# Turning an expert's gathered rows: by a transposing DMA, or by TensorE and VectorE

## What was changed

The transposing DMAs are gone. The plain DMAs now fetch whole rows (784 bytes) into `xg`. TensorE turns them block by block (128 rows, three transposes each, seven blocks) into the two PSUM banks of the attention scores, and VectorE copies each block to `xgt`. This is done in four groups (`NX`), of two blocks but for the last, behind slots 7 to 10 of the step before; for the first expert, ahead of its step. `choose` reads the four words at their new places.

```diff
-                wait(sp, "f1d", NQ * (n - 1))
-                for hf in range(2):
-                    wait(sp, f"xtd{hf}", 16 * n)
-                    r0 = n * CAP + hf * HALF
-                    sp.dma_start(xgt[:, place, :, hf * HALF:(hf + 1) * HALF], xg_d[r0:r0 + HALF, 0:D].bitcast(F16),
-                                 transpose=True).then_inc(S[f"xtd{hf}"], 16)
                 wait(sp, "xld", 32 * n)
+                wait(sp, "gtp", NX * (n - 1))
                 wait(sp, "sel", 4 * (n - 1))
-                sp.dma_start(xg[:, place, 0:FB, :], xg_d[n * CAP:n * CAP + FB * P, D:ROW].rearrange("(b p) n -> p b n", p=P)).then_inc(S["xld"], 16)
-                sp.dma_start(xg[0:CAP - FB * P, place, FB, :], xg_d[n * CAP + FB * P:(n + 1) * CAP, D:ROW]).then_inc(S["xld"], 16)
+                sp.dma_start(xg[:, place, 0:FB, :], xg_d[bass.ds(n * CAP, FB * P), :].rearrange("(b p) n -> p b n", p=P)).then_inc(S["xld"], 16)
+                sp.dma_start(xg[0:CAP - FB * P, place, FB, :], xg_d[bass.ds(n * CAP + FB * P, CAP - FB * P), :]).then_inc(S["xld"], 16)
...
         def m_pe(pe, t, par, prep, one, two):
+            def rows_t(q):
+
+                if q == 0:
+                    wait(pe, "xld", 32 * (t + 2))
+                wait(pe, "gte", NX * (t + 1) + q - 1)
+                for b in range(2 * q, min(2 * q + 2, NB)):
+                    for c in range(3):
+                        o = xtb[q % 2][:, ((b % 2) * 3 + c) * P:((b % 2) * 3 + c) * P + BLK[b]]
+                        mm = pe.transpose(o, xg[0:BLK[b], 1 - par, b, c * DH:(c + 1) * DH].bitcast(F16), ident[0:BLK[b], 0:BLK[b]])
+                mm.then_inc(S["gtp"], 1)
+
             if one:
                 wait(pe, "w1hd", 3 * (t + 1))
                 wait(pe, "w1ld", 2 * (t + 1))
+                wait(pe, "gte", NX * (t + 1))
             for q in range(NQ):
                 if one:
                     hf, m = divmod(q, 6)
-                    if m == 0:
-                        wait(pe, f"xtd{hf}", 16 * (t + 1))
                     wait(pe, "gld", NQ * t + q - 2)
...
+                if prep and PREP0 <= q < PREP0 + NX:
+                    rows_t(q - PREP0)
...
         def m_dve(v, ch, t, par, prep, one, two):
+            def rows_e(q):
+                wait(v, "gtp", NX * (t + 1) + q + 1)
+                for b in range(2 * q, min(2 * q + 2, NB)):
+                    i = v.tensor_copy(xgt[:, 1 - par, :, b * P:b * P + BLK[b]],
+                                      xtb[q % 2][:, (b % 2) * 3 * P:((b % 2) * 3 + 3) * P].rearrange("p (c n) -> p c n", c=3)[:, :, 0:BLK[b]])
+                i.then_inc(S["gte"], 1)
+
...
+            if prep and not one:
+                for q in range(NX):
+                    rows_e(q)
             for q in range(NQ):
...
                 if q - 1 in F2AT and (one, two)[F2AT[q - 1][0]]:
                     second(*F2AT[q - 1])
+                if prep and one and PREP0 <= q < PREP0 + NX:
+                    rows_e(q - PREP0)
...
-        xg = sb("xg", [P, 2, NB, ROW - D], I32)
+        xg = sb("xg", [P, 2, NB, ROW], I32)
...
+        xtb = [b[:, :].bitcast(F16) for b in sps]
+        NX = (NB + 1) // 2
...
+        PREP0 = 7
```

More of the change, by code:

```diff
@@ L584, in build @@
         S = {n: sem(n) for n in names}
-        names = "mchain w1d w2d b2d xld sel xtd0 xtd1 w1hd w1ld w2hd w2ld f1d gld hhd hld f2d b2h b2l y2d add".split()
+        names = "mchain w1d w2d b2d xld sel gtp gte w1hd w1ld w2hd w2ld f1d gld hhd hld f2d b2h b2l y2d add".split()
         S.update({n: sem("m_" + n) for n in names})
@@ L1870, in choose @@
                 x_ = xg[:, par]
-                wt = [x_[:, :, WC - D + z].bitcast(F32) for z in range(2)]
+                wt = [x_[:, :, WC + z].bitcast(F32) for z in range(2)]
                 fixed(v)
@@ L1875, in choose @@
                     for z, op in ((0, ALU.is_equal), (1, ALU.not_equal)):
-                        ch.done(v.scalar_tensor_tensor(wsel[r, par, z, b], x_[r, b, EC - D].bitcast(F32), iota8[r, bass.ds(t, 1)],
+                        ch.done(v.scalar_tensor_tensor(wsel[r, par, z, b], x_[r, b, EC].bitcast(F32), iota8[r, bass.ds(t, 1)],
                                                        wt[z][r, b], op, ALU.mult))
-                    v.tensor_copy(tok[r, par, b, 0], x_[r, b, TC - D]).then_inc(S["sel"], 1)
+                    v.tensor_copy(tok[r, par, b, 0], x_[r, b, TC]).then_inc(S["sel"], 1)
                 ch.here(v)
```

## What the kernel has to compute

```python
logits = x @ Wr                                   # x = layernorm(h)
topk_p, topk_i = jax.lax.top_k(softmax(logits), 2)
capacity = int(4608 / 8 * 1.5)                    # 864 rows for one expert
hidden = gelu(einsum('bsd,edh->bseh', x, w1) + b1)     # 192 -> 768
expert_out = einsum('bseh,ehd->bsed', hidden, w2) + b2 # 768 -> 192
h = h + einsum('bse,bsed->bsd', cw, expert_out)
```

## Where the time went without the edit

| what | value |
|---|---|
| median of three runs | 812.09 us |
| the profiled execution: its own time, its span | 812.66 us, 810.8 us |
| busy: TensorE, VectorE, ScalarE, GpSimd | 88%, 78%, 72%, 63% |
| steps of the experts, from the first matmul on `xgt` to the end | 615.0 to 810.8 us |
| TensorE busy, 660 to 680 us, granted clock | 19.14 of 20 us, 1.00 |
| VectorE and ScalarE busy, same stretch | 12.21 and 15.63 us |
| granted clock 611 to 615, 615 to 620, 620 to 630 us | 0.50, 0.50, 0.97 |
| transposing DMAs issued in steps 1 to 3 at | 631.99, 655.06, 678.13 us |

### One profiled run, no edit

How to read it: one execution, slowest core, us unless ns; L and a number is a source line. 1 busy time by engine, 2 the same in 40 slices (tenths; PEclk the granted TensorE clock), 3 DMA queues, 4 the chain that set the end, 5 groups by cost and what they waited for, 6 DMA issues and landing times. The chain is left out here.

```text
span 810.8 us, 25048 instructions
## 1 busy us (share of the span) xinstructions
PE 716.7 (88%) x9371; PEld 597.5 (74%) x9371; DVE 630.5 (78%) x1792; ACT 586.7 (72%) x1383; POOL 507.7 (63%) x612
## 2 busy tenths in 40 slices
PE   3599489999999999999999999988606999999994
PEld 3599367888888888888888888876503777777774
DVE  6883378899999999999999999998662555566651
ACT  1876268888888888788888888776345766767760
POOL 7846525566577877778777877866650444544455
PEclk9799799999999999999999999998856999999998
DMA  9944113111111212121211213410007776666533
GB/s 285 241 131 90 50 60 107 36 39 31 23 46 52 57 27 55 50 55 47 52 50 48 61 33 105 123 42 10 23 10 156 147 149 129 102 134 128 83 34 34
DMA packets 118280, 63.58 MB, mean 78 GB/s; under 512 B 76206, under 2 KB 112795, under 8 KB 117904
## 3 DMA queue, kind: packets, MB, share of 16 engines
q1 hardware_dynamic: 106896, 51.24, 25.9%
q0 software_dynamic: 11264, 10.74, 7.9%
HBM read 34.29 MB, written 24.15 MB: 72 GB/s over the span
## 5 line engine op out<-in xcount | busy, mean ns | idle before, releaser
L1606 POOL TENSOR_TENSOR pl<-p,ph 128x384 f16<-128x384 f32 x144 | 130.8, 915 | 52.6 <-ACT ph L1448 51.6
L1917 POOL DMA_INDIRECT out<-y,tok x56 | 89.2, 1593 | 106.7 <-DVE y L1890 100.9
L1430 ACT ACTIVATE p<-sps,nm 128x144 f32<-128x144 f32 (+1 forms) x432 | 129.0, 390 | 18.8 <-DVE nm L922 16.6
L1898 DVE TENSOR_TENSOR h<-g,h 128x432 f16<-128x432 f32 x96 | 58.4, 608 | 85.3 <-ACT h L1859 85.0
L686 PE MATMUL pj<-xt,wqkvh 128*128 128x256 f16 x648 | 107.5, 275 | 4.4 <-DVE qk L960 3.0
L1655 POOL DMA_INDIRECT xg_d<-rows,sli x64 | 66.1, 1033 | 44.3 <-DVE sli L1250 31.2
L932 DVE COPY pt<-ptp 128x896 f16<-128x896 f16 (+1 forms) x144 | 86.5, 606 | 0.9 <-PE ptp L748 0.2
L922 DVE TENSOR_REDUCE nm<-sps 128x3 f32<-128x432 f32 (+1 forms) x144 | 81.7, 589 | 4.8 <-PE sps L732 4.5
L686 PE MATMUL pj<-xt,wqkvl 128*128 128x256 f16 x432 | 83.0, 274 | 0.0
L960 DVE SCALAR_TENSOR_TENSOR qk<-pj,qk 128x512 f16<-128x512 f32 x108 | 72.1, 681 | 13.1 <-ACT qk L1413 13.1
L1413 ACT ACTIVATE qk<-pj 128x512 f16<-128x512 f32 x108 | 64.9, 625 | 22.6 <-PE pj L686 22.5
(11 more groups left out here) (248 smaller groups left out, 2359.5 us busy)
## 6 DMA issues: line engine op xcount, KB each, us to landing
stage<-in_L_ffn_w SPq DMA_DIRECT2D x16, 384.0 KB, 6.0
xg_d<-zbuf SPq DMA_DIRECT2D x8, 588.0 KB, 5.9
stage<-in_L_ffn_w SPq DMA_DIRECT2D x8, 576.0 KB, 5.5
out<-h SPq DMA_DIRECT2D x36, 96.0 KB
vi<-vimg_d SPq DMA_DIRECT2D x192, 16.2 KB
hin<-in_txt SPq DMA_DIRECT2D x16, 192.0 KB, 2.8
hres<-in_txt SPq DMA_DIRECT2D x16, 192.0 KB, 3.0
stage<-in_L_ffn_w SPq DMA_DIRECT2D x16, 192.0 KB, 6.0
```

The source lines that it names most:

```text
L1430: i = a.activation(p32[:, u % 2, r, lo:SEQ], sps[u % 2][:, r * SEQ + lo:(r + 1) * SEQ], ACT.Exp, bias=nm[:, u % 2, r:r + 1])
L1606: g.tensor_tensor(pl[:, u % 2, :, :], p32[:, u % 2, :, IT:SEQ], ph[:, u % 2, :, :], ALU.subtract).then_inc(S["pll"], 1)
L1917: g.indirect_dma_start(out, bass.IndirectOffsetOnAxis(ap=tok[0:n, 1 - par, u, :], axis=0), y2[0:n, 1 - par, u, :], None, compute_op=ALU.ad ...
```

## A guess before measuring

It took TensorE to bound the expert steps (busy 19.14 of 20 us), with a DMA ending the wait at their start. 812.1 + 4.8 (start) + 3.6 (steps) = 820.5 us, range 816.0 to 824.5.

## Measured

Change in run time: +1.1%.

The changed kernel took 820.48 us (median of four runs, 820.3 to 820.84); the kernel before took 812.09 us beside it (811.2 to 812.66). The ratio is 1.0106, interval 1.0092 to 1.012: 8.4 us slower. The profiled execution of the changed kernel spans 817.7 us, a little less than any of the seven other executions on record (818.1 to 819.3 us).

A forecast was written before the change was run, and what follows sets the result against it.

The forecast's parts named there:

- the first load: Ahead of the expert steps: the plain load of all the first expert's rows, 677 KB, was taken to land in 5.9 us.
- The start: Before the first matmul: plain load and turning move it from 615.01 to 620.3, 5.3 us later; plus 4.8 us after clock give-back.
- The turning: Ahead of the first matmul: four groups of transposes and copies through two banks were to take about 3.3 us.
- The clock: At the start: the transposes use up part of the low clock the first matmuls had, giving back only 0.5 us.
- ScalarE's part: In step 0: behind the first matmuls ScalarE sets the pace, so only 0.5 us of the clock's gain was given back.
- Step 0: In the first expert's step: it was to lose some 0.6 us, part of the plus 3.6 us for the steps.
- The steady steps: Six later steps: 1.15 us of transposes each, 0.65 us falling into the wait before slot 9, so 0.5 us lost each.

## Afterwards

### Why the prediction was right, and which of its terms were off

The forecast was 820.5 us, and the kernel took 820.48 us against 812.09 before. The direction, the causes and the size held. Two terms of the sum were off, in opposite directions: the first load was priced 1.2 us too high and the transposes of the first step 0.4 us too low. And 0.8 us of the measured loss has no place in the traces, so that the total was met so closely is in part luck.

In this part a step is the work on one expert (0 to 7), and a slot one twelfth of it: a first-product block, in seven of the twelve followed by a second-product block.

**The main cause.** The transposing DMA held up no engine on the path after the first expert: in the kernel before, the only wait of TensorE for it was the one at the start. The change took that free work and put it at two places: in series between the first load and the first matmul, and into the steps, where TensorE sets the time. With the turning by TensorE and VectorE for the first expert alone, the kernel took 817.07 us (4.2 us over the kernel before on that chip); with it for all experts but the first, 818.24 us (5.3 us over). From the issue of the first load to the last matmul of the second product these two are 3.8 and 4.1 us longer than before, and the whole change 7.6 us.

**The start.** Forecast: the first matmul moves by 5.3 us (a plain load of 5.9 us, then a turning of 3.3 us, against 3.9 us). Measured: it moves by 4.2 us. The turning was right, 3.38 us. The load was the mis-sized term: 4.69 us to the first transpose. The forecast had priced it by the weights' load of 576 KB (5.5 us) and a little more for size (677 KB in thousands of bytes; 661.5 KB, 588.0 and 73.5, as the list of DMA issues counts). That one is issued together with four loads of 384 and 192 KB; the rows' load had only a small one beside it. That this is the reason was not tried. The Trainium skill says under "Advanced Engine Details and Errata", X-Bar Transpose (TRN2), that transposing DMAs are as fast as regular ones. The traces agree only roughly: at the median a transposing DMA of half an expert's rows (324 KB) landed in 3.7 us, a plain one of 588 KB in 4.2 us.

**The clock.** Forecast: 0.5 us comes back, because the transposes use up part of the low clock, and no more, because behind them ScalarE sets the pace of step 0. Measured: the granted clock was 0.50 (1.2 GHz) during the transposes and for two slots of the first product instead of three, so the third slot took 1.08 us where it had taken 1.80. By the end of step 0, 0.42 us was left of it. That is the difference to a kernel with the same transposes in step 0 and the transposing DMA kept for the first expert, whose third slot took 1.79 us and whose step 0 took 19.39 us against 18.97. TensorE lost 0.15 us in a wait for ScalarE and 0.12 us in one for VectorE's copies. So the term was right, and so was ScalarE's part in it. How much the third slot gains is not steady: in the four other kernels that begin in the same way, one trace of each, it took 1.21, 1.53, 1.55 and 1.59 us. Whether that differs by kernel or by execution stays open.

**Step 0.** Forecast: its transposes cost "some 0.6" us, for which no reason was given. Measured: 0.99 us, which is 19.39 us against 18.40 where only the transposes inside step 0 were added and the clock stayed as before. Nearly all of their 1.15 us is paid there: TensorE had no such gap to put them in as it has in the later steps. Start, clock and step 0 together were forecast at 5.4 us and measured at 4.74 (4.17 - 0.42 + 0.99).

**The steady steps.** Forecast: 1.15 us of transposes in a step, 0.65 us of which fall into TensorE's wait ahead of slot 9, so 0.5 us a step. Measured: steps of 23.54 us against 23.07, that is 0.47 us, and that wait down from 5.0 to 0.9 us over the steps. The wait is one for VectorE, which had still to weight an earlier block. That the place does this, and not the missing DMAs, was shown by moving the turning ahead of slot 4: the wait was back at 5.1 us, a step was 24.21 us, and the kernel took 824.56 us. That the transposes are what is paid for, and not the copies, was shown by doubling each: with each copy made twice a step was 23.6 us (820.37 us in all), with each transpose made twice 24.33 us (825.09 us in all).

**The rest.** 0.8 us of the measured 8.4 isn't in the traces from the first load on. Executions differ by that much and more in the attention part ahead of it, which the change doesn't touch: the traces reach the first load between 610.50 and 612.98 us. Whether all of the 0.8 us is such scatter stays open.

The Trainium skill, "VectorE: DVE Perf Modes", Rules for kernel authors, advises TensorE for a 128x128 transpose where PSUM will do as destination. Taken alone, that fits the traces here (a transpose follows the last in 0.055 us), but in this kernel TensorE is the engine without room, 22.21 of 23.07 us busy in a step, and after the first expert it never waited for the transposing DMA, issued a step ahead. The measurement decides: 8.4 us slower.

### What to carry to other kernels

Ask first whether anything waits for a transfer, and only then how slow it is: here the transposing DMA issued a step ahead cost nothing, and moving its work to the busiest engine cost that work less the idle gaps which it could reach. Place added work close ahead of an existing wait, behind the work that the wait depends on; further ahead, it pushed the wait along (0.47 us against 1.14 us a step here, by placement alone). Where the first use has nothing to hide behind, count landing and turning in series (4.69 and 3.38 us here). And when a stretch speeds up, ask which engine is the next to be waited for: of the 0.71 us that the clock gave the third slot, 0.42 us reached the end of the step.

### What was not expected of the hardware

- A plain load of 588 KB in pieces of 784 bytes landed in 4.2 us at the median, one of 576 KB in pieces of 768 bytes from the weights in 6.1 us in the same kernel. Neighbours in the queues are a likely reason, which no run here shows.
- A gap of 0.35 us on TensorE was listed as a wait of 0.19 us, and one of 1.03 us in the kernel before as 0.86 us. What a wait can absorb is better read from the distance between the instructions around it.
- The granted clock stayed at 0.50 through the 21 transposes (TensorE busy for 2.52 of 3.38 us) and two slots of the first product, and with no transposes through three slots. How much of the slow stretch the transposes take over differed between five traces with the same start: the third slot took 1.08 to 1.59 us, against 1.79 and 1.80 us without transposes ahead.
